# Attention phase regrouped: a second load queue, small reciprocals, paired score products in four banks, exponentials in three

**Profiler page.** One profiled execution on the slowest core, in us unless ns is written; L12 is line 12 of the kernel. 1 busy time (PEld: TensorE's weight loads), 2 busy tenths in 40 slices (PEclk: granted clock), 3 DMA queues, 4 the chain that ended last, 5 costly groups with the idle time before them and its releaser, 6 DMA issues. The chain is left out here.

```text
span 2260.9 us, 29368 instructions
## 1 busy us (share of the span) xinstructions
PE 1903.7 (84%) x9520; PEld 1261.6 (56%) x9520; DVE 1232.5 (55%) x2967; ACT 792.0 (35%) x1321; POOL 738.7 (33%) x934
## 2 busy tenths in 40 slices
PE   5478888889888885399999928989989857999997
PEld 3143434334343333288888824747565645888886
DVE  4356666656665753843434445656566676434342
ACT  2035444554544453311111105454455551111111
POOL 3525362643535231122222222423333222222221
PEclk8559788986986988699999968999899987999999
DMA  6422332422333212600000031010101062000000
GB/s 186 141 82 95 95 106 75 138 76 92 97 97 119 77 31 86 238 22 25 24 29 26 16 111 75 1 75 1 75 1 76 1 244 72 25 27 25 29 23 9
DMA packets 85552, 160.67 MB, mean 71 GB/s; under 512 B 18456, under 2 KB 45852, under 8 KB 84256
## 3 DMA queue, kind: packets, MB, share of 16 engines
q1 hardware_dynamic: 67424, 108.18, 14.1%
q0 software_dynamic: 17984, 50.62, 7.0%
HBM read 102.26 MB, written 45.22 MB: 65 GB/s over the span
## 5 line engine op out<-in xcount | busy, mean ns | idle before, releaser
L652 ACT ACTIVATE a_probs<-a_ps_e 128x1024 f32<-128x1024 f32 (+3 forms) x384 | 303.3, 812 | 262.3 <-PE a_ps_e L808 257.9
L796 PE MATMUL a_ps_m<-a_k_st,a_q_st 64*128 64x512 f32 (+3 forms) x768 | 249.3, 446 | 110.2 <-DVE a_peak L412 50.6
L412 DVE CUSTOM_DVE_ANT_0 a_ps_m<-a_ps_m,a_causal 128x512 f32<-128x512 f32 (+3 forms) x512 | 241.9, 512 | 118.5 <-PE a_ps_m L796 117.1
L1387 PE MATMUL g_ps_y<-g_w_d,x_res 128*128 x1120 | 253.3, 379 | 2.7 <-DVE x_res L1157 2.7
L416 DVE TENSOR_REDUCE a_peak<-a_ps_m 128x1 f32<-128x512 f32 x256 | 170.4, 687 | 137.7 <-PE a_ps_m L796 136.4
L796 PEld LDWEIGHTS a_ps_m<-a_k_st,a_q_st 64*128 64x128 f32 x768 | 138.2, 228 | 184.8 <-DVE a_peak L412 87.0
L1387 PEld LDWEIGHTS g_ps_y<-g_w_d,x_res 128*128 128x128 f32 x1120 | 212.3, 190 | 34.5 <-issue 3.2
L535 POOL TENSOR_SCALAR_AFFINE_SELECT a_probs<-a_probs 128x256 f32<-128x256 f32 x256 | 103.1, 408 | 376.0 <-ACT a_probs L652 372.1
L808 PE MATMUL a_ps_e<-a_q_st,a_k_st 64*128 64x512 f32 (+3 forms) x768 | 205.8, 482 | 7.6 <-DMA a_q_st<-a_low_and_less 5.6
L808 PEld LDWEIGHTS a_ps_e<-a_q_st,a_k_st 64*128 64x128 f32 x768 | 96.9, 217 | 200.5 <-issue 125.6
L824 PE MATMUL a_ps_a<-a_probs,a_vals 128*32 128x512 f32 (+3 forms) x1536 | 202.8, 607 | 2.2 <-POOL a_probs L535 2.2
(11 more groups left out here) (269 smaller groups left out, 3719.3 us busy)
## 6 DMA issues: line engine op xcount, KB each, us to landing
a_q_st<-a_scr_q POOLq DMA_DIRECT2D x32, 512.0 KB, 4.0
a_k_st<-a_scr_k POOLq DMA_DIRECT2D x32, 512.0 KB, 4.9
m_spread_acs<-m_acs_rows SPq DMA_DIRECT2D x8, 2048.0 KB, 9.3
a_scr_q<-a_high SPq DMA_DIRECT2D x36, 256.0 KB
a_scr_k<-a_high SPq DMA_DIRECT2D x36, 256.0 KB
a_swapped<-a_raw SPq DMA_DIRECT2D x64, 128.0 KB, 2.1
g_w_gu<-L_ffn_Wg SPq DMA_DIRECT2D x8, 1024.0 KB, 12.0
g_w_gu<-L_ffn_Wu SPq DMA_DIRECT2D x8, 1024.0 KB, 14.0
```

Of the source, the lines that this page charges most:

```text
L412: nc.vector.tensor_tensor_reduce(ps_m[:, bank, 0:w], ps_m[:, bank, 0:w], causal[:, 512 - w:], 1.0, MASKED, ALU.add, ALU.max, peak[:, p % 2 ...
L652: nc.scalar.activation(probs[:, N % RING, :, q0:], ps_e[:, N % 2, :, q0:], ACT.Exp, scale=DH ** -0.5).then_inc(exp_done, 1)
L796: nc.tensor.matmul(bank[:, 0:w], q_st[rows(r), p % BUFS, i * P:(i + 1) * P], k_st[rows(r), p % BUFS, 512 * c:512 * c + w], start=True, sto ...
L1387: last = nc.tensor.matmul(ps_y[:, 0:D], hid_t[:, f * P:(f + 1) * P], w_d[:, bass.ds(e, 1), f].rearrange("p a d -> p (a d)"), start=(f == 0 ...
```

**Starting point.**

| what | value |
|---|---|
| time, median of 3 runs | 2264.7 us (2252.42 to 2266.2) |
| the profiled execution: its time, its span | 2262.66 us, 2260.9 us |
| PE busy | 1903.7 us (84%) |
| DVE busy | 1232.5 us (55%) |
| ACT busy | 792.0 us (35%) |
| POOL busy | 738.7 us (33%) |
| granted TensorE clock, mean | 0.876 of full speed |

**Computes.**

```python
x = x + attn_a(layernorm(x), ...)      # 16 heads of 16, causal, rotary, low-rank adapters
x = x + ffn(layernorm(x), ...)         # 4 experts, the best one per token
x = x + attn_b(layernorm(x), ...)      # a Mamba-2 layer
x = x + ffn(layernorm(x), ...)

def attn_a(x, starts, W*, A*, B*):
    Q, K, V = multilora(x, q), multilora(x, k), multilora(x, v)   # x W^T + (x A^T) B^T
    Q, K = rope(split(Q)), rope(split(K))
    scores = where(causal, Q @ K.T / sqrt(16), -inf)
    out = softmax(scores) @ V
    return multilora(out, o)
```

**Modification.**

- Load queues: the adapters, their starts and the rotary table are now issued by ScalarE, the rest by SyncE. Weights come first; the second to fourth sequences of x are loaded after the first heads' Q and K have been stored. The four weight transposes wait for the four W alone.
- The first heads' rotation moves from GpSimd to VectorE, and their rounding goes ahead of the evacuation of V.
- The reciprocal is taken on the sums packed as 128 x 32, which are then stored and spread; before, it was taken on the spread 128 x 512.
- The two heads' score chunks are issued as a pair, in 4 banks (3 before), and cuts fall between pairs.
- The shifted products have 3 banks (4 before), handed on one by one; the exponential is taken for each head by itself.
- The last projection waits for each half of the sequence apart.

```diff
-    BANKS = 3
+    BANKS = 4
+    HEAD_BANKS = 3
-        return min(TOTAL, 2 * NC * whole + sum(x <= at - whole for x in chunk_at))
+        return min(TOTAL, 2 * NC * whole + sum(x <= at - whole for x in chunk_at) // 2 * 2)
-        ps_e = ctx.enter_context(nc.psum_tensor("a_ps_e", [P, 2, 2, 512], F32))
+        ps_e = ctx.enter_context(nc.psum_tensor("a_ps_e", [P, HEAD_BANKS, 512], F32))
...
             def invert(B, c):
-                dve.wait_ge(den_in[c], 16 * (B + 1))
-                nc.vector.reciprocal(den[:, c], den[:, c]).then_inc(inverted, 1)
+                dve.wait_ge(sums_in[c], 16 * (B + 1))
+                nc.vector.reciprocal(sums[:, c], sums[:, c]).then_inc(inverted, 1)
+            def turn_first(i):
+                half = slice(i // 2 * 512, i // 2 * 512 + 512)
+                dve.wait_ge(swap_in[i], 32)
+                nc.vector.tensor_tensor(raw[:, i], raw[:, i], rope[:, 0, half], ALU.mult).then_inc(dve_step, 1)
...
             def exponential(U, n):
                 N = U * CORE + n
-                act.wait_ge(shifted_ps, N + 1)
...
-                nc.scalar.activation(probs[:, N % RING, :, q0:], ps_e[:, N % 2, :, q0:], ACT.Exp, scale=DH ** -0.5
-                                     ).then_inc(exp_done, 1)
+                for r in range(2):
+                    act.wait_ge(shifted_ps, 2 * N + r + 1)
+                    nc.scalar.activation(probs[:, N % RING, r, q0:], ps_e[:, (2 * N + r) % HEAD_BANKS, q0:], ACT.Exp,
+                                         scale=DH ** -0.5).then_inc(exp_done, 1)
...
             def scores(k):
-                p, (i, c, r) = k // NC, CHUNKS[k % NC]
-                bank = bank_of(("chunk", k))
+                p, (i, c, _) = k // NC, CHUNKS[k % NC]
+                banks = [bank_of(("chunk", k + r)) for r in range(2)]
...
-                nc.tensor.matmul(bank[:, 0:w], q_st[rows(r), p % BUFS, i * P:(i + 1) * P],
-                                 k_st[rows(r), p % BUFS, 512 * c:512 * c + w], start=True, stop=True).then_inc(score_ps, 1)
+                for r in range(2):
+                    nc.tensor.matmul(banks[r][:, 0:w], q_st[rows(r), p % BUFS, i * P:(i + 1) * P],
+                                     k_st[rows(r), p % BUFS, 512 * c:512 * c + w], start=True, stop=True
+                                     ).then_inc(score_ps, 1)
...
             def shifted(U, n):
-                if N >= 2:
-                    pe.wait_ge(exp_done, N - 1)
+                if N >= 1:
+                    pe.wait_ge(exp_done, max(2 * N + 2 - HEAD_BANKS, 1))
...
-                pe.wait_ge(normed, 4 * b + 4)
+                pe.wait_ge(normed, 4 * b + 3 + i // 2)
```

More of the change, by code:

```diff
@@ L163, in attention @@
              [("lora", 0, m) for m in (2, 3)] + [("v", 0, i) for i in range(4)])
-    AMID = {8: ("qk", 1, 0), 16: ("qk", 1, 1), 24: ("qk", 1, 2), 28: ("max", 0), 32: ("qk", 1, 3), 54: ("max", 1)}
+    AMID = {9: ("qk", 1, 0), 17: ("qk", 1, 1), 25: ("qk", 1, 2), 29: ("max", 0), 33: ("qk", 1, 3), 55: ("max", 1)}
     LATE = [("out", BATCH - 1, i) for i in range(4)]
@@ L209, in attention @@
         den = sb("den", [P, 2, 512])
+        sums = sb("row_sums", [P, 2, 32])
         out_t = sb("out_t", [P, DT, SEQ])
@@ L240, in attention @@
         sums_d = nc.dram_tensor("a_sums", (2, 2, 2, GROUP, 512), F32, kind="Internal").ap()
-        w_in, x_in, tables_in = sem("w_in"), [sem(f"x_in{b}") for b in range(BATCH)], sem("tables_in")
+        inverse_d = nc.dram_tensor("a_inverse", (2, 2, 2 * GROUP, 512), F32, kind="Internal").ap()
+        w_in, b_in, x_in, tables_in = sem("w_in"), sem("b_in"), [sem(f"x_in{b}") for b in range(BATCH)], sem("tables_in")
+        rope_in = sem("rope_in")
         dve_step, pool_step, wt_ps, wt_sb, scr_ready, scr_filled = (
@@ L258, in attention @@
         out_in = [sem(f"out_in{c}") for c in range(2)]
+        sums_in = [sem(f"sums_in{c}") for c in range(2)]
+        inverse_out = [sem(f"inverse_out{c}") for c in range(2)]
         den_in = [sem(f"den_in{c}") for c in range(2)]
@@ L269, in _ @@
             x = A["x"]
-            sp.dma_start(X[:, 0:T], x[:, 0:T]).then_inc(x_in[0], 16)
             for m, name in enumerate("qkvo"):
                 sp.dma_start(w_nat[:, m], A["W" + name].rearrange("(t p) d -> p t d", p=P)).then_inc(w_in, 16)
+            for half in range(2):
+                sp.dma_start(X[:, half * HALF:(half + 1) * HALF], x[:, half * HALF:(half + 1) * HALF]
+                             ).then_inc(x_in[0], 16)
+            for m, name in enumerate("qkvo"):
                 for t in range(2):
                     sp.dma_start(b_nat[:, m, t], A["B" + name][:, t * P:(t + 1) * P, :].rearrange("e p r -> p e r")
[L275 to L279, removed]
+                                 ).then_inc(b_in, 16)
             sp.wait_ge(scr_ready, 2)
@@ L285, in _ @@
                                      high[:, n]).then_inc(scr_filled, 16)
-            for b in range(1, BATCH):
-                sp.dma_start(X[:, b * T:(b + 1) * T], x[:, b * T:(b + 1) * T]).then_inc(x_in[b], 16)
             def swap(blk, i):
@@ L316, in collect, with gather_sums @@
                                  ).then_inc(out_in[c], 16)
-            def divide(U, c):
+            def gather_sums(U, c):
                 B = U // 2
@@ L322, in divide, with store_inverse, spread_inverse @@
                 if B >= 1:
+                    sp.wait_ge(inverse_out[c], 16 * B)
+                sp.dma_start(sums[:, c], sums_d[B % 2, c].rearrange("a u (k q) -> (a u k) q", q=32)
+                             ).then_inc(sums_in[c], 16)
+            def store_inverse(B, c):
+                sp.wait_ge(inverted, 2 * B + c + 1)
+                sp.dma_start(inverse_d[B % 2, c].rearrange("u (k q) -> (u k) q", q=32), sums[:, c]
+                             ).then_inc(inverse_out[c], 16)
+            def spread_inverse(B, c):
+                sp.wait_ge(inverse_out[c], 16 * (B + 1))
+                if B >= 1:
                     sp.wait_ge(normed, 2 * B - 1 + c)
-                sp.dma_start(den[:, c], sums_d[B % 2, c].rearrange("a u q -> (a u) q").unsqueeze(1).to_broadcast(
-                    [2 * GROUP, DH, 512])).then_inc(den_in[c], 16)
+                sp.dma_start(den[:, c], inverse_d[B % 2, c].unsqueeze(1).to_broadcast([2 * GROUP, DH, 512])
+                             ).then_inc(den_in[c], 16)
             for i in range(4):
@@ L330, in _ @@
                 keep(0, i)
+            for b in range(1, BATCH):
+                sp.dma_start(X[:, b * T:(b + 1) * T], x[:, b * T:(b + 1) * T]).then_inc(x_in[b], 16)
             for i in range(4):
@@ L340, in _ @@
                         collect(U - 1, 1)
-                    if U >= 1 and n == 4 and (U - 1) % 2 == 1:
-                        divide(U - 1, 1)
+                    if U >= 2 and U % 2 == 0 and n == 4:
+                        gather_sums(U - 1, 1)
+                    if U >= 2 and U % 2 == 0 and n == 8:
+                        store_inverse(U // 2 - 1, 1)
+                    if U >= 2 and U % 2 == 0 and n == 10:
+                        spread_inverse(U // 2 - 1, 1)
                     if g % 2 == 1 and more and n in (4, 6, 8, 11):
@@ L351, in _ @@
                     if n == 13 and U % 2 == 1:
-                        divide(U, 0)
+                        gather_sums(U, 0)
+                    if n == 18 and U % 2 == 1:
+                        store_inverse(U // 2, 0)
+                    if n == 20 and U % 2 == 1:
+                        spread_inverse(U // 2, 0)
             collect(UNITS - 1, 1)
-            divide(UNITS - 1, 1)
+            gather_sums(UNITS - 1, 1)
+            store_inverse(UNITS // 2 - 1, 1)
+            spread_inverse(UNITS // 2 - 1, 1)
             sp.wait_ge(normed, UNITS)
@@ L361, in _ @@
             step(nc.vector.tensor_copy(causal[:, 512 - P:], C["neg"][:, 0]))
-            dve.wait_ge(tables_in, 16 * 6)
+            dve.wait_ge(tables_in, 16 * 5)
             step(nc.vector.tensor_copy(starts[:], starts_i[:]))
@@ L430, in invert @@
             def invert(B, c):
-                dve.wait_ge(den_in[c], 16 * (B + 1))
-                nc.vector.reciprocal(den[:, c], den[:, c]).then_inc(inverted, 1)
-            dve.wait_ge(x_in[0], 16)
+                dve.wait_ge(sums_in[c], 16 * (B + 1))
[4 more added lines that the diff above has]
+                nc.vector.tensor_tensor(raw[:, i], raw[:, i], rope[:, 0, half], ALU.mult).then_inc(dve_step, 1)
+                step(nc.vector.tensor_tensor(swapped[:, i % 2], swapped[:, i % 2], rope[:, 1, half], ALU.mult),
+                     wait=False)
+                step.n += 1
+                dve.wait_ge(dve_step, step.n)
+                nc.vector.tensor_tensor(raw[:, i], raw[:, i], swapped[:, i % 2], ALU.add).then_inc(rotated, 1)
+            dve.wait_ge(x_in[0], 32)
             moments(0)
+            for t in range(HALF):
+                norm(0, t)
             merge(0, 0)
             merge(0, 1)
-            for t in range(T):
```

(88 more changed lines are left out.)

**Forecast.** The prediction took TensorE, waiting for banks, to bound the attention loop. Pairs -40, reciprocals -25, start -12 and exponentials +15 summed to -62 us, so about 2203 us, with a range of 2130 to 2255.

**Outcome.** Run time went down by 2.9%.

| | before | after |
|---|---|---|
| time, median of 4 runs | 2258.56 us (2250.92 to 2266.2) | 2191.85 us (2185.0 to 2202.4) |
| span of the profiled execution | 2260.9 us | 2183.1 us |
| from the first score product to the first shifted product | 81.83 to 130.5 us | 75.49 to 127.6 us |
| the 16 units: first shifted product to last exponential | 130.5 to 862.3: 731.8 us | 127.6 to 790.4: 662.8 us |
| the rest, from the last exponential to the end | 1398.6 us | 1392.7 us |

The kernel is faster by 66.7 us, a ratio of 0.9709 (95% interval 0.9651 to 0.9767). Of the 78 us between the two profiled spans, 69 lie in the units, 2.9 before them and 5.9 behind them.

What follows compares the result with a forecast made beforehand.

Steps and rivals of the forecast that it cites:

- The reciprocals: VectorE's queue in the attention loop: 16 of 3.35 us leave it, 54 us in all, of which 25 us counted as gain.
- Issuing the two heads' score products as a pair: Attention loop: overlap at ratio 0.56 would cut the score products' 249.3 us union to 190; 40 us counted as gain.
- The three banks for the exponentials: Attention loop: 384 more exponentials add 69 us of ScalarE, and shifted products wait for the step before; cost 15 us.
- The prediction's rival: Shifted products: three banks stall TensorE 0.25 us in each of 384 steps, 96 us, giving about 2285 us; slower had chance 0.09.
- The start: Before the first score product (81.83 us): rotation on VectorE and weights first bring it earlier; 12 us counted as gain.

**Why the prediction was right in its sum and wrong in its parts.**

The forecast was 2203 us, 62 us less; the kernel took 2191.85 us, 66.7 us less (ratio 0.9709, interval 0.9651 to 0.9767).

**Main cause.** The small reciprocals give most of the gain. With them alone in the kernel before, it took 2213.5 us against 2259.1 (ratio 0.9816, 0.9763 to 0.9868), 46 us less; with the wide ones put back, the changed kernel took 2246.9 us, 55 us more. A chain of kernels shows the rest. From 2213.5 us, the split exponentials in three banks, the even cuts and the new start made it 2244.3 us, 31 more. The fourth bank for the score products then made it 2191.6 us, 53 less, and the joint issue changed nothing (2191.9 us); the ratios to the kernel before are 0.9816, 0.9946, 0.9713 and 0.9709. So all else is worth about 22 us beside the small reciprocals, and beside the wide ones only 7 (2246.9 against 2253.5 us, ratio 0.9969, 0.9942 to 0.9996).

**The reciprocals were counted at 25 us of their 54, as TensorE "has other work" while they run: this step failed, as it counted idle time alone.** As idle time of TensorE the 25 us were near. It fell by 19 us in the units with the small reciprocals alone, and rose by 24 us with the wide ones put back into the changed kernel. But the busy time moved too, by 27 and 29 us. Busy time times granted clock, an estimate of the work, stayed the same (517 and 519 us, 491 and 487 us), so by it these 27 and 29 us are the clock: 0.82 against 0.86, and 0.88 against 0.83. The prediction read a clock of 0.78 and left it out of its sum.

One reciprocal shows how. TensorE's order is fixed, so the first score product whose bank VectorE hasn't emptied holds back all other work behind it: after the 3.35 us reciprocal at 215.64 us TensorE stood idle for 3.26 us. In the 10 us that followed, the granted clock was 0.53 of full speed, near the lower of its two levels (1.2 of 2.4 GHz), and eight products by the values took 1.93 us where they had taken 1.07. In the kernel before, such waits stand right behind 14 of the 16 reciprocals, 39 us in all; the idle time fell by 19 without them, so about half was had back elsewhere. The Trainium skill's page "TensorE: Matmul & The Clock Gate", section "Loop structure matters more than you think", says that a loop with a long DMA wait between its matmuls runs them cold, and one that keeps them back to back stays warm. The trace shows the like after a wait for VectorE, with 1.93 us behind the stall and 1.06 us in the kernel after, where none stands there.

Not all of it need be the length of the instruction. VectorE also waited for the load of the sums ahead of its reciprocals, 10.5 us in the units of the kernel before and 4.2 us with the small ones alone, 18.1 us with the wide ones put back and 4.4 us in the changed kernel (all without the last unit's wait). No run separates the two.

**Issuing the two heads' score products as a pair was counted at 40 us: it gave nothing by itself.** With each product waiting for its own bank, and all else as changed, the kernel took 2191.6 us. The overlap did come, and deeper than forecast (their union in the units fell from 222 to 137 us), but it neither needed the joint issue nor set the time. With single waits in four banks the union was 151 us; with a joint wait in three banks it was 159 us, and the kernel took 2277.1 us. What the time needed was the fourth bank: with single waits the kernel took 2191.6 us in four banks and 2244.3 us in three, 53 us apart, with unions of 151 and 177 us. The prediction had no term for it. In three banks the joint wait does harm: 2277.1 us with it, 2244.3 without. The Trainium skill's page "TensorEngine Tiling (Array Packing)", section "Restrictions and Gotchas", says that row tiling raises the pressure on PSUM, since different row tiles write to different banks. The 53 us are in line with it.

**The three banks for the exponentials were counted at a cost of 15 us: the sign was right, and the size is 15 to 31.** Two pairs of kernels bear on it. With three banks for the maxima and joint waits, the kernel took 2277.1 us with split exponentials and 2262.3 us with joint ones in four banks, 15 us apart. With three banks and single waits, a kernel with split exponentials, the new start and even cuts took 2244.3 us, one with joint exponentials in four banks, the old start and uneven cuts 2213.5 us, 31 us apart, of which 20 lie in the units. There TensorE's waits for exponentials before the shifted products were 49.7 and 1.7 us. The prediction's rival, a stall of 0.25 us in each of the 384 steps, 96 us, came about by half: in the changed kernel these waits are 48.5 us, against 1.7 before. So the bank that was taken from the exponentials costs some 15 to 31 us, and as the fourth bank of the maxima it gives 53.

**The start was counted at 12 us: no gain is shown.** The first score product did come earlier, at 75.49 us and not 81.83, but the first shifted product at 127.6 and 130.5 us, 2.9 us apart. That is no more than traces of one start differ: with the small reciprocals alone, which leave the old start as it was, it came at 127.7 us, and with the wide ones put back, which leave the new start as it was, at 129.1. VectorE was still held by the later sequences of x, as the prediction had warned and then sized too small. Its timeline after, with rows of TensorE:

```profile
68.89 2.71 DVE L401 BATCH_NORM_STATS2 row_statistics<-x_res 128x6 f32<-128x256 f32 x8 [19.11 <-DMA x_res<-L_attn_a_x]
...
84.94 2.71 DVE L401 BATCH_NORM_STATS2 row_statistics<-x_res 128x6 f32<-128x256 f32 x8 [8.39 <-DMA x_res<-L_attn_a_x]
...
88.45 1.28 DVE L442 TENSOR_REDUCE a_peak<-a_ps_m 128x1 f32<-128x512 f32 x2
...
89.87 0.80 PE L841 MATMUL a_ps_m<-a_k_st,a_q_st 64*128 64x512 f32 x2 [13.16 <-DVE a_peak L442]
```

The first four score products fill the four banks, and TensorE then stands for 13.16 us until VectorE has the third later sequence.

So the sum came out by two errors that cancelled: too little for the reciprocals (25 where 46 to 55 were measured), and too much for the rest (37 net where about 22 were left). That 2203 lies so near to 2192 is in part luck. What stays open is how the split exponentials, the even cuts and the new start share the 31 us.

**What to carry to other kernels.**

When an engine with a fixed order waits on another engine's banks, a long instruction in that other engine's queue can cost about its whole length, though that engine is busy little more than half the time; look for the longest one and shrink it first (here 16 reciprocals, from 3.35 to 0.35 us each, 48 us in all, for 46 us of time). Count a stall of TensorE twice: the idle time, and the products after it at the lower clock, which the windows behind the stall show. Before pairing products for overlap, see that there are banks for two pairs; with three banks a joint wait made the kernel 33 us slower, and with four no joint wait was needed.

**What was not expected of the hardware.**

The clock made up about half of what the wide reciprocals cost: of 53 us in the units, 29 were the same products at a mean granted clock of 0.83 and not 0.88. And products of two halves of the rows overlapped with no joint issue: with single waits in four banks the union of the 712 score products in the units was 150.5 us, with 712 x 0.380 = 271 us if added up.
